# Splitting the multiply by r of the scanned state between the vector engine and GpSimd

### Which function is being tuned?

```python
def step(S, inp):
    rt, kt, vt, dt = inp
    kv = kt[..., :, None] * vt[..., None, :]
    ot = jnp.einsum('bhk,bhkv->bhv', rt, S + bonus[None, :, :, None] * kv)
    return (S * dt[..., :, None] + kv, ot)
_, o = jax.lax.scan(step, S0, (r_t, k_t, v_t, decay))   # 32 heads, 8 keys, 16 values
```

### What does the change do?

A copy of r is made in SBUF by ScalarE, in the area of `eT`, which is free once the decay is made. GpSimd multiplies value rows 2 and 3 of each unit by it, the vector engine rows 0 and 1 by r in PSUM. The tensor engine waits for both.

```diff
+        rT = eT
@@ tensor engine, f_reduce
                     pe.wait_ge(*read_out("front", n, "r"))
+                pe.wait_ge(s["rs_pool"], 8 * n + u + 1)
@@ scalar engine
+            def f_receptance(n):
+                job = use("front", n, "r")
+                act.wait_ge(job.full, job.before + 1)
+                act.wait_ge(*filled("front", n, "decay"))
+                f(rT, job.bank[:], ACT.Copy).then_inc(s["rT_done"], 1)
@@ scalar engine, turn: behind k_round_y(k, 1)
                 if ahead:
+                    f_receptance(p)
                     f_gate(p, 0)
@@ vector engine, f_bonus
                 ve.wait_ge(job.full, job.before + 1)
+                ve.wait_ge(s["rT_done"], n + 1)
@@ vector engine, f_outputs
-                v.tensor_tensor(S[:, :, 0:C], S[:, :, 0:C],
-                                r.bank[:, C * m:C * m + C].unsqueeze(1).to_broadcast([P, 4, C]), ALU.mult
+                v.tensor_tensor(S[:, 0:2, 0:C], S[:, 0:2, 0:C],
+                                r.bank[:, C * m:C * m + C].unsqueeze(1).to_broadcast([P, 2, C]), ALU.mult
@@ GpSimd
+            def f_outputs(n, units):
+                for u in units:
+                    if u == 0:
+                        gp.wait_ge(s["rT_done"], n + 1)
+                    if u < 7:
+                        gp.wait_ge(s["scanned"], 7 * n + u + 1)
+                    else:
+                        gp.wait_ge(*read_out("front", n, "decay"))
+                    S = state[u % 2][:, 2:4, 0:C]
+                    m = u // 4
+                    g.tensor_tensor(S, S, rT[:, C * m:C * m + C].unsqueeze(1).to_broadcast([P, 2, C]), ALU.mult
+                                    ).then_inc(s["rs_pool"], 1)
@@ GpSimd, turn
                 if scan:
-                    f_products(n, range(1, 6))
+                    for u in range(1, 6):
+                        f_products(n, range(u, u + 1))
+                        f_outputs(n, range(u - 1, u))
                     f_bonus(n, 0)
-                    f_products(n, range(6, 8))
+                    for u in range(6, 8):
+                        f_products(n, range(u, u + 1))
+                        f_outputs(n, range(u - 1, u))
+                    f_outputs(n, range(7, 8))
                 if cross_now:
                     k_attn(k, 0)
```

More of the change, by code:

```diff
@@ L282, in decoder_layer @@
                  "edge", "kept", "delta_done", "xz_done", "mixed", "mixed_k", "gtanh", "rkb_done", "vrep_in0", "vrep_in1", "vrep_in2",
-                 "kv_ready", "s0_set", "scanned", "rs_ready", "carried",
+                 "kv_ready", "s0_set", "scanned", "rs_ready", "rs_pool", "rT_done", "carried",
                  "red_part", "bt_done", "sq_done", "rsd_done", "on_done", "gna_done",
```

### What did one profiled run look like?

The page is one execution under the profiler, slowest core; times in us unless marked ns, Lnnn a source line. Parts: engine busy times, 40 slices in busy tenths (PEclk is TensorE's granted clock), DMA queues, the critical chain, the costliest instruction groups (busy, mean ns, idle before and its releaser), DMA issues.

```text
span 1455.0 us, 15352 instructions
## 1 busy us (share of the span) xinstructions
PE 1149.8 (79%) x4982; PEld 696.1 (48%) x4982; DVE 909.4 (63%) x1432; ACT 550.4 (38%) x1240; POOL 320.1 (22%) x200
## 2 busy tenths in 40 slices
PE   6972856147588998898989998989899899878665
PEld 3551423035244754574457445744674466435343
DVE  3520843066977686677667857775778677765353
ACT  3110112334143634364436344435444354454442
POOL 1111210012422142215212512151224214301000
PEclk9986886679799999999899999989999999999787
DMA  7444353335221052005200510141024103220000
GB/s 295 153 159 152 102 185 139 110 115 205 89 89 37 16 159 88 1 27 162 74 1 30 174 58 0 46 160 58 1 78 126 58 4 99 87 87 29 15 1 15
DMA packets 63609, 126.77 MB, mean 87 GB/s; under 512 B 5408, under 2 KB 38432, under 8 KB 59040
## 3 DMA queue, kind: packets, MB, share of 16 engines
q1 hardware_dynamic: 61504, 110.98, 22.4%
q10 hardware_dynamic: 2016, 14.68, 3.0%
HBM read 71.12 MB, written 20.97 MB: 63 GB/s over the span
## 4 chain that ended last, share of the span: by engine, by line
PE 38%; DVE 21%; issue 14%; DMA 8%; ACT 7%; POOL 7%; SPq 6%; DVEq 0%; POOLq 0%; ACTq 0%
PE bank L435 17%; PE bank L662 7%; POOL work L1741 4%; DVE work L1395 4%; PE bank L708 3%; DMA wf<-in_pairs 3%; DVE work L1518 3%; DMA work<-work 3%; SPq L338 3%; DVE work L1517 2%; ACT work L916 2%; PE bank L591 2%; DVE work L1350 2%; SPq L370 2%; PE bank L531 2%
## 5 line engine op out<-in xcount | busy, mean ns | idle before, releaser
L435 PE MATMUL bank<-work,wp 128*128 128x256 f32 (+2 forms) x1024 | 247.6, 397 | 32.4 <-DVE work L1350 17.9
L435 PEld LDWEIGHTS bank<-work,wp 128*128 128x128 f32 (+2 forms) x1024 | 188.7, 189 | 86.2 <-issue 45.1
L1395 DVE TENSOR_TENSOR_SCAN work<-bank,work 128x256 f32<-128x256 f32 x256 | 171.3, 733 | 82.0 <-POOL work L1741 77.2
L1741 POOL TENSOR_TENSOR work<-work 128x1024 f32<-128x1024 f32 x64 | 153.2, 2397 | 256.9 <-DMA work<-work 256.9
L435 PE MATMUL bank<-wf,work 128*128 128x512 bf16 (+1 forms) x800 | 195.5, 398 | 11.8 <-issue 4.5
L1732 POOL TENSOR_TENSOR work<-work 128x512 f32<-128x512 f32 x64 | 75.4, 1200 | 400.4 <-DVE work L1350 400.4
L435 PEld LDWEIGHTS bank<-wf,work 128*128 128x128 bf16 (+1 forms) x800 | 81.1, 105 | 119.0 <-issue 22.8
L591 PE MATMUL bank<-work,wp 128*64 128x256 f32 x512 | 77.1, 430 | 58.3 <-DVE work L1366 53.3
L662 PE MATMUL bank<-gv,work 128*128 128x512 f32 x256 | 118.5, 612 | 0.0
L435 PE MATMUL bank<-gv,work 128*128 128x512 f32 x256 | 117.6, 603 | 0.8 <-ACT work L1013 0.6
L1022 ACT ACTIVATE work<-bank,st 128x64 f32<-128x64 f32 x256 | 76.2, 328 | 96.7 <-DVE st L1453 96.7
(11 more groups left out here) (139 smaller groups left out, 1594.4 us busy)
## 6 DMA issues: line engine op xcount, KB each, us to landing
work<-work SPq DMA_DIRECT2D x256, 128.0 KB, 2.4
gv<-g_scratch SPq DMA_DIRECT2D x16, 1024.0 KB, 7.6
wf<-in_pairs SPq DMA_DIRECT2D x8, 1792.0 KB, 17.6
gv<-v_scratch ACTq DMA_DIRECT2D x14, 1024.0 KB, 5.2
v_scratch<-wf SPq DMA_DIRECT2D x32, 256.0 KB
g_scratch<-gv SPq DMA_DIRECT2D x8, 1024.0 KB, 16.5
work<-in_ffn SPq DMA_DIRECT2D x6, 1088.0 KB, 5.0
work<-in_ffn SPq DMA_DIRECT2D x3, 1920.0 KB, 7.0
```

The lines of the kernel that those rows point to most:

```text
L435: last = mm(dst, l, r, start=(n == 0), stop=(n == len(pairs_) - 1), **kw)
L1395: last = v.tensor_tensor_scan(S[:, vv, 1:C + 1], decay.bank[:, C * m:C * m + C], vrep(n, u)[:, vv, :], S[:, vv, 0:1], ALU.mult, ALU.add)
L1741: g.tensor_tensor(kv, kv, kT[:, m, :].unsqueeze(1).to_broadcast([P, 4, C]), ALU.mult).then_inc(s["kv_ready"], 1)
```

### What were the times without the change?

| what | value |
|---|---|
| time, median of 3 runs | 1461.55 us (1456.05 to 1462.44) |
| the profiled execution: its time / its span | 1456.8 us / 1455.0 us |
| PE busy | 1149.8 us (79%) |
| DVE busy | 909.4 us (63%) |
| ACT busy | 550.4 us (38%) |
| POOL busy | 320.1 us (22%) |
| mean granted TensorE clock | 0.906 |

### What did the forecast say?

The prediction took the order of work, not one busy engine, as the bound: tensor-engine transposes wait for GpSimd's attention scaling. It summed 1461.5 + 48 (later transposes) - 5 (vanished waits) + 10 (copy of r) = 1514 us, range 1489 to 1536.

### Faster or slower?

The kernel now needs 4.1% more time.

| | before | after |
|---|---|---|
| time, median of 4 runs | 1458.8 us (1455.32 to 1462.44) | 1520.33 us (1518.46 to 1521.75) |
| ratio after / before | | 1.0412 (95% interval 1.0382 to 1.0443) |
| span of the profiled execution | 1455.0 us | 1519.9 us |
| DVE busy / POOL busy | 909.4 / 320.1 us | 880.7 / 406.9 us |
| mean granted TensorE clock | 0.906 | 0.887 |

What follows compares the result with a forecast made beforehand.

Steps and rivals of the forecast that it cites:

- the larger term of the forecast: End of each scan-and-attention turn: GpSimd's unit 7 multiply delays attention scaling and transposes; 6.8 us in seven turns, 48 us.
- The transposes start 8 us later: Attention transposes after unit 7's scan: start at about 838.5 instead of 830.59; less 1.2 us scan gain, 6.8 us a turn.
- the 5 us of the sum: Behind the attention transposes: short waits vanish, giving back about 5 us of the 48 us.
- The vector engine's saving: Vector engine's multiply by r: about 0.6 us less per unit; two shorter multiplies end the scan about 1.2 us earlier.
- The bonus product waits for the copy of r: Ahead of the quantizing pass: ScalarE's copy stands behind its rounding; pass and transposes about 1.75 us later, six turns, 10 us.
- GpSimd's own multiplies fit into its waits for transfers: GpSimd's program: its added half multiplies fit into transfer waits; no time was added to the sum for them.
- The way to the other side: Matmuls behind attention transposes absorb the wait; shorter multiplies set the pace, 7 turns times 2.4 us, 1445 us; faster: chance 0.07.

### Why the prediction came out nearly as forecast, and which step missed

Forecast were 1514 us (1489 to 1536), measured 1520.33 us. The main cause of the loss, and the larger term of the forecast, is the order of work on GpSimd: the last multiply by r was put ahead of the scaling of the attention weights, so that the scaling, and the tensor engine's transposes that need it, wait for the last scan of the chunk. Putting only the scaling ahead of the last two multiplies again, with everything else of the change kept, took the ratio to the kernel before from 1.0412 to 1.0115, so 43 us of a loss of about 60 (39 us by the medians).

Point by point, with one turn of the program laid side by side in the traces of before and after, and all seven turns beside it:

- *The transposes start 8 us later, less 1.2 us that the scan gains; 48 us in seven turns, less 5 us given back behind them.* In the one turn it was 8.10 us, less 1.03 us, less 0.46 us given back; over the seven turns it was 7.5 us on average, less 1.0 to 3.0 us in six of them and nothing in the first, less 0.2 us given back, so that the 5 us of the sum were 1.4. These misses nearly cancel, and that is luck. The 43 us that the sum made of it and the 43 us that the reorder gave back agree within the 6 us to which the latter is known.
- *The vector engine's saving comes in ahead of the end of the scan, by two of the shorter multiplies.* In the one turn this held for units 6 and 7 only, the last two of the eight pieces of the scan. In units 2 to 5 the tensor engine was busy 20.96 of 21.00 us, and the faster vector engine just waited for it. Leaving half of the multiply out of the kernel before, with nothing put in its place, made it 0.33% faster: that was the whole prize, 4.8 us.
- *The bonus product waits for the copy of r, 1.75 us in six turns, 10 us.* The delay itself was 1.81 us in each of the six, 10.9 us. The step that missed is that nothing more hangs on it: the copy put ahead of ScalarE's rounding, with all else of the change kept, gave back 15 us by the ratios (1.0412 to 1.0309; 11 us by the medians), although 0.3 us of the delay a turn stayed. Left out was the clock. The tensor engine waited 2.20 to 2.27 us there instead of 0.39 to 0.46 us. In three of the six turns it was then granted 0.57 to 0.59 of its clock over 4 us, where it had 1.00 before, and lost another 1.7 us; with 0.3 us in two more turns that is 5.6 us. With the copy first the wait was 0.72 us and the clock 1.00 in all six turns.
- *GpSimd's own multiplies fit into its waits for transfers.* In the main they did. GpSimd's waits for transfers ahead of the product by k fell from 256.9 to 174.9 us while its busy time grew by 86.8 us. With both orders mended, the scaling ahead of the last two multiplies and the copy ahead of the rounding, and GpSimd still doing its half, the kernel came to 1.0021 (1.0000 to 1.0042) of the time before. Against the kernel that left half of the multiply out, that is 8 us more, so the split is not free; it cost about what it gave.
- *The way to the other side was that the matmuls behind the transposes absorb the wait.* They gave back 0.46 us in the one turn, 0.2 us a turn on average: the end of the turn hangs on a sum of squares that the tensor engine makes behind the transposes and behind these matmuls, so all of them moved together with the wait.

The Trainium skill, PSUM — Partial Sum Buffer, section "Engine vs sequencer instructions", says that GpSimd's queue is strictly first in, first out. The traces agree: the scaling started at 864.28 us, when the multiply ahead of it had run, although GpSimd had stood idle for 3.04 us just before that multiply and the scaling's own input, a reciprocal of the vector engine, had been ready since 855.58 us.

What stays open is the first of the seven turns. It grew by 12.3 us, and 5.8 us of that lie ahead of the end of its last scan, where the prediction had a gain. With both orders mended this turn was still 4.6 us longer than before. Passes of the vector engine that ran slower beside GpSimd's products stand in it (3.31 and 3.33 us instead of 1.29 us), but no run was made to show how much of the turn hangs on them.

### What carries over to other kernels?

Work given to an idle engine costs by what it stands in front of: look in that engine's program for the next instruction that another engine waits for, and give that one the earlier place. Before splitting an operation, leave half of it out and time that; here it shows 0.33%, because another engine sets the pace of the loop. A copy made to feed the split is a new producer, and it belongs ahead of any long instruction on its engine that does not need to come first.

### What did the runs show of the hardware?

- A wait of the tensor engine of 2.26 us was followed by 4 us at a mean granted clock of 0.61, so a part of them ran at 1.2 GHz; after a wait of 0.72 us at the same place the clock stayed at 2.4 GHz. Sixteen matmuls of 128x256 in float32 took 4.98 us in the first case, 3.67 us in the second, and the wait of 2.26 us cost another 1.68 us. It does not do so every time: behind waits of 2.20 to 2.27 us at this place the clock of the next 4 us was 0.57 to 0.62 in three of six turns of the kernel after and in five of six where only the scaling had been moved, while behind 0.72 us it was 1.00 in all twelve turns of the two kernels with the copy first.

The Trainium skill, TensorE: Matmul & The Clock Gate, section on the HAM clock gate, names the same two levels, the lower one for an idle engine; the traces agree with both.

- In the kernel after, GpSimd's product by k took 3.38 us where it overlapped with the vector engine's quantizing pass (float32 to bfloat16, 1.22 us, begun 0.05 us earlier), against a median of 2.36 us: about 1.02 us more. It was 3.34 to 3.41 us at this place in all six such turns, and with the copy first, where the two do not overlap, 2.35 to 2.37 us. Beside the scans and the multiplies by r, which read one of their two tensors from PSUM, it took 2.35 to 2.36 us as ever, and the scans 2.67 to 2.68 us. The slow product was not on the path here. In the first of the seven turns it was the vector engine that ran slower: its passes with one input (float32, 128x2176) took 3.31 and 3.33 us beside such products, instead of 1.29 us.

The Trainium skill, SBUF — State Buffer, section "Who interferes with whom", says that the vector engine in some modes of a one-input operation takes the ports that GpSimd uses, for a whole instruction, and that one input from SBUF outside those modes does not contend; the durations agree with it.
